# Conditional residual chain, one core: another order of the preamble's loads, bias copies and PSUM banks

**Profile.** How to read it: one execution, slowest core, us unless ns; L and a number is a source line. 1 busy time by engine, 2 the same in 40 slices (tenths; PEclk the granted TensorE clock), 3 DMA queues, 4 the chain that set the end, 5 groups by cost and what they waited for, 6 DMA issues and landing times.

```text
span 500.2 us, 17847 instructions
## 1 busy us (share of the span) xinstructions
PE 485.1 (97%) x7968; PEld 478.3 (96%) x7968; DVE 336.5 (67%) x415; ACT 279.6 (56%) x417; POOL 154.6 (31%) x148
## 2 busy tenths in 40 slices
PE   5996999999999999999999999999999999999996
PEld 4885999999999999999999999999999999999995
DVE  1836777876666666877667676777767677777423
ACT  4551355555665555655666555565566555565544
POOL 3843432232414343322414243423324133320110
PEclk9998899999999999999999999999999999999998
DMA  8682856577766565567765646656676646552224
GB/s 312 240 276 60 267 170 193 181 211 214 212 196 192 156 177 181 167 207 211 212 212 172 195 143 196 196 175 199 212 211 199 211 122 179 174 191 74 86 86 169
DMA packets 38252, 93.01 MB, mean 186 GB/s; under 512 B 3856, under 2 KB 24600, under 8 KB 34208
## 3 DMA queue, kind: packets, MB, share of 16 engines
q1 hardware_dynamic: 38032, 91.34, 58.4%
q10 hardware_dynamic: 144, 0.52, 0.3%
HBM read 54.10 MB, written 37.75 MB: 184 GB/s over the span
## 4 chain that ended last, share of the span: by engine, by line
PE 96%; DVE 2%; DMA 1%; issue 0%; ACT 0%; DVEq 0%; ACTq 0%
PE cv_ps L477 56%; PE aux_ps L457 19%; PE aux_ps L500 14%; PE cv_ps L404 2%; PE cv_ps L417 1%; DMA m_rep<-in_net_dram 1%; PE cv_ps L500 1%; DVE x_lo L730 0%; DVE x_lo L743 0%; PE aux_ps L361 0%; PE aux_ps L428 0%; PE cv_ps L437 0%; DVE x_hi L737 0%; ACT L578 0%; PE cv_ps L361 0%
## 5 line engine op out<-in xcount | busy, mean ns | idle before, releaser
L477 PE MATMUL cv_ps<-x_hi,conv_lo 32*128 32x512 f32 x1536 | 254.9, 392 | 0.0
L477 PE MATMUL cv_ps<-x_lo,conv_hi 32*128 32x512 f32 x1536 | 254.8, 391 | 0.0
L477 PE MATMUL cv_ps<-x_hi,conv_hi 32*128 32x512 f32 x1536 | 254.2, 390 | 0.0
L750 DVE SCALAR_TENSOR_TENSOR x_lo<-cv_ps,d_all,x_hi 128x512 fp32r<-128x512 f32 x128 | 92.7, 751 | 125.3 <-ACT x_hi L604 124.6
L614 ACT ACTIVATE y_all<-aux_ps,e_all 128x512 f32<-128x512 f32 x124 | 83.9, 689 | 124.7 <-PE aux_ps L500 121.6
L477 PEld LDWEIGHTS cv_ps<-x_lo,conv_hi 32*128 32x128 f32 x1536 | 137.7, 184 | 0.5 <-issue 0.3
L477 PEld LDWEIGHTS cv_ps<-x_hi,conv_lo 32*128 32x128 f32 x1536 | 137.7, 184 | 0.2
L477 PEld LDWEIGHTS cv_ps<-x_hi,conv_hi 32*128 32x128 f32 x1536 | 137.5, 184 | 0.2
L604 ACT ACTIVATE x_hi<-cv_ps,d_all 128x512 fp32r<-128x512 f32 x128 | 88.2, 689 | 58.4 <-PE cv_ps L477 55.3
L457 PE MATMUL aux_ps<-x_hi,a_hi 32*128 32x512 f32 x512 | 96.9, 398 | 4.5 <-DVE x_lo L730 4.5
L457 PE MATMUL aux_ps<-x_lo,a_hi 32*128 32x512 f32 x512 | 96.5, 394 | 0.0
(11 more groups left out here) (101 smaller groups left out, 487.9 us busy)
## 6 DMA issues: line engine op xcount, KB each, us to landing
x_sb<-in_x_dram SPq DMA_DIRECT2D x31, 1024.0 KB, 6.6
out_dram<-y_all SPq DMA_DIRECT2D x62, 512.0 KB, 7.4
a_rep<-a_pairs SPq DMA_DIRECT2D x64, 128.0 KB, 7.2
m_rep<-m_pairs SPq DMA_DIRECT2D x64, 128.0 KB, 7.0
a_pairs<-a_all SPq DMA_DIRECT2D x1, 1920.0 KB, 7.3
m_pairs<-m_all SPq DMA_DIRECT2D x1, 1792.0 KB, 12.5
m_all<-in_mix_dram SPq DMA_DIRECT2D x2, 512.0 KB, 5.9
x_sb<-in_x_dram SPq DMA_DIRECT2D x2, 512.0 KB, 7.3
```

The source lines that it names most:

```text
L477: mm = pe.matmul(cv_ps[:, g, :], w[rows(g), j, :], a[n % 2][rows(g), q, s:s + T], start=(i == 0), stop=(i == steps - 1))
L750: nc.vector.scalar_tensor_tensor(x2_lo[n % 2][:, g, :], cv_ps[:, g, :], d_all[:, n, g:g + 1], x2_hi[n % 2][:, g, :].bitcast(F32), ALU.add, ...
```

**Timings so far.**

| what | us |
|---|---|
| median of 3 runs | 501.07 (500.84 to 501.55) |
| profiled execution, its own time | 502.02 |
| span of the profile | 500.2 |
| PE busy | 485.1 (97%) |
| VectorE busy | 336.5 (67%) |
| ScalarE busy | 279.6 (56%) |
| mean granted TensorE clock | 0.99 |

**Computes.**

```python
def cond1x1(x, embedding, W0, b0, W1, b1, W2, b2, weight, bias_k):      # layers L0, L2, L3
    h = gelu(embedding @ W0 + b0)
    h = gelu(h @ W1 + b1)
    att = softmax(h @ W2 + b2)                                          # (32, 8)
    agg_w = einsum('bk,koi->boi', att, weight[..., 0])                  # a 128x128 matrix per batch
    agg_b = att @ bias_k
    return einsum('boi,bih->boh', agg_w, x) + agg_b[:, :, None]

def conv(x, c, weight, c_weight, bias):                                 # layer L1: 9 taps, 4 groups
    out = conv_general_dilated(x, weight, padding=[(4, 4)], feature_group_count=4)
    return out + (c @ c_weight.T)[:, :, None] + bias[None, :, None]

x = x + cond1x1(x, cond_128, L0...)     # x is (32, 128, 2048) f32
x = x + conv(x, cond_128, L1...)
x = x + cond1x1(x, cond_128, L2...)
x = x + cond1x1(x, cond_128, L3...)
```

**Modification.**

- `mix[:, 0]` goes third on SyncE's queue, ahead of `consts`, in place of ScalarE's queue.
- The mixture rounds take three pairs of PSUM banks in turn in place of two, so a round waits for the copies of the third round before it, not of the second.
- The three networks' hidden layers have a bank each, and each gelu waits for its own network's matmul alone.
- `d_ps` and `c0_ps` move to other banks; one warming matmul ahead of the rounds goes; `bias_0` stands ahead of the first quad product.
- VectorE copies `e_all` behind x1's low part of batch 0 and the split of x of batch 1; ScalarE's wait for it moves down to its first use.

```diff
+        MIX_RING = 3
         def mix_bank(n, half):
-            return prep_ps[(2 * n + half) % RING]
+            return (*prep_ps, aux_ps[:, 2, :], aux_ps[:, 3, :])[2 * (n % MIX_RING) + half]
...
-        h_ps = [[cv_ps[:, h, 0:B]] + [aux_ps[:, 2 + h, B * n:B * (n + 1)] for n in range(NL - 1)] for h in range(2)]
+        h_ps = [[cv_ps[:, h, 0:B]] + [aux_ps[:, 2 * h + n, 0:B] for n in range(NL - 1)] for h in range(2)]
-        d_ps = aux_ps[:, 3, 96:96 + G * B].rearrange("p (g n) -> p g n", g=G)
+        d_ps = aux_ps[:, 1, 128:128 + G * B].rearrange("p (g n) -> p g n", g=G)
-        c0_ps = aux_ps[:, 2, 256:256 + B]
+        c0_ps = aux_ps[:, 1, 256:256 + B]
...
             sp.dma_start(net_sb[:, N_W1:], net[:, N_W1:]).then_inc(net2_loaded, DMA)
+            sp.dma_start(mix_f[0], mix[:, 0]).then_inc(mix_loaded[0], DMA)
             sp.dma_start(consts_sb[:], consts).then_inc(consts_loaded, DMA)
...
             def bias_d():
                 pe.wait_ge(bias_loaded, 2 * DMA)
+                pe.wait_ge(att_t_ready, 1)
...
             def mixture(n):
-                wait(pe, mix_out_v, n - 1)
-                wait(pe, mix_out_a, n - 1)
+                wait(pe, mix_out_v, n + 1 - MIX_RING)
+                wait(pe, mix_out_a, n + 1 - MIX_RING)
...
             def bias_0():
-                pe.wait_ge(att_t_ready, 1)
...
             attention()
-            warm(1)
             for n in range(MIXES):
                 mixture(n)
             bias_d()
+            bias_0()
             quad_product(0)
-            bias_0()
...
             def gelu(layer, n):
-                act.wait_ge(h_made[layer], NL if n else 1)
+                act.wait_ge(h_made[layer], n + 1)
...
-            act.dma_start(mix_f[0], mix[:, 0]).then_inc(mix_loaded[0], DMA)
...
-            act.wait_ge(e_out, 1)
             for n in range(B):
...
+                if n == 1:
+                    act.wait_ge(e_out, 1)
...
-            dve.wait_ge(e_made, 1)
-            nc.vector.tensor_copy(e_all[:], e_ps).then_inc(e_out, 1)
             dve.wait_ge(bias_out, 2)
             x1_out(0)
             split_x(1, 0)
             split_x(1, 1)
+            dve.wait_ge(e_made, 1)
+            nc.vector.tensor_copy(e_all[:], e_ps).then_inc(e_out, 1)
```

**Estimate beforehand.** TensorE, 97% busy, was taken to bound the kernel, so a head start in the preamble should pass through nearly whole. Terms of -8.8 us in all, with 0.4 us against, gave a forecast of 492.7 us, between 489.5 and 496.0.

**Effect.** Run time went down by 1.6%.

The changed kernel takes 493.48 us (median of 4 runs, 491.73 to 494.37), the kernel before 501.31 us beside it (500.84 to 501.70): a ratio of 0.984, 95% interval 0.9811 to 0.9869. It is 7.8 us, or 1.6%, faster. The profiled execution took 493.25 us; its span is 491.5 us, 8.7 us shorter than before. The 8.7 are more than the 7.8 between the medians because the execution profiled before took 502.02 us, which is 0.7 above its kernel's median.

What follows compares the result with a forecast made beforehand.

Steps and rivals of the forecast that it cites:

- The wait shrinks by 4.0 us: TensorE's two waits for batch 1's split, 3.00 and 1.51 us: moving e_all's copy behind leaves 0.5 us, -4.0 us.
- The clock gives back 2.5 us: Behind that wait, 6.2 us at the lower clock cost about 3 us; without idle time -2.5 us was counted.
- Without the idle time the clock most likely stays at 2.4 GHz: Step behind the wait for the split: no idle time, so most likely full clock; counted as -2.5 us.
- The rounds gain 1.2 us: Mixture rounds: a third pair of banks lets copies overlap, 0.89 us a round becomes about 0.77, -1.2 us over ten.
- The dropped matmul gains 0.5 us, loads and gelus 0.6: Preamble: the 0.80 us warming matmul goes, -0.5; gelus wait for their own matmul, net's first load has no rival, -0.6.
- Layer 0 of batch 2 waits 0.4 us for VectorE's next split: Set against the gain: layer 0 of batch 2 may wait for a split so far covered by the slow clock, 0.4 us.
- The way to a slower kernel: Consts land behind first-layer weights, or the clock stays low through the rounds; later stages wait for loads: about 503 us; slower 0.04.

**Why the prediction was right.**

The forecast was 492.7 us, between 489.5 and 496.0; the kernel takes 493.48. The main cause of the gain is the place of one small copy. VectorE runs its program in order, and the copy of the result's bias, 0.19 us long, waited 8.67 us for TensorE's matmuls of that bias while x1's low part and the split of batch 1 stood behind it, for which TensorE then waited in turn. With that copy moved and nothing else, the kernel took 495.39 us where the kernel before took 501.62 (ratio 0.9862, interval 0.9835 to 0.9890). With everything else changed and the copy left in its place it took 498.55 us (0.9928, 0.9902 to 0.9953). By the medians the two parts are worth 6.2 and 3.1 us, 9.3 in all, where the whole change took off 7.8; by the spans of the profiled executions, 6.2 and 2.7 us, 8.9 in all, where it took off 8.7. So they add up to within some 1.5 us.

That the sum came out so near is in part luck, since its errors cancel: the clock's term was 1.4 us too large, the term for the dropped matmul, the loads and the gelus 1.0 us too small, and 0.4 us that were set against them never came.

Point by point:

- **The wait shrinks by 4.0 us.** Right, a little less: from 3.00 and 1.51 us to 0.87, 3.6 us. The prediction left 0.5 us of wait. What it did not see is that GpSimd splits the next batch's matrix in just that time: VectorE's cast took 1.10 us in place of 0.68, its subtraction 2.19 in place of 1.22. The trace before has the same two lengths, 1.10 and 2.18 us, beside another of GpSimd's splits, so it could have been read there. With GpSimd held back until VectorE was done, they took 0.69 and 1.22 us and the wait was gone. The Trainium skill's page "SBUF — State Buffer", section "SBUF: two separate sides", says that VectorE and GpSimd share one pair of ports as an exclusive lock: a GpSimd instruction, or a VectorE instruction of certain kinds (one with two SBUF inputs is among them), has it to its end, and the other is blocked; the trace agrees that they hold each other up, and shows it as longer instructions on both (GpSimd's cast 1.34 us beside VectorE, 0.61 alone).
- **The clock gives back 2.5 us.** Right in mechanism, mis-sized. That the idle time lowers the clock, and that this costs time, was shown by filling the waits of the kernel before with spare matmuls and leaving all else: granted clock 1.00 throughout, the stretch from the second half of layer 0 of batch 1 to layer 0 of batch 2 took 9.88 us in place of 12.52, and the kernel 499.61 us in place of 501.26. In the changed kernel the same stretch took 11.43 us: behind the 0.87 us of wait that was left, the clock stood for some 3.4 us at the lower level, and 1.1 us came back and not 2.5. What failed is the step "Without the idle time the clock most likely stays at 2.4 GHz". Idle time was left, and even without any the clock can fall: in the profiled run with the load order changed alone it fell for 3.4 us at about 29 us, while TensorE was busy without a gap; why is open. How often the changed kernel meets such a fall differs by execution: the mean granted clock of its span was 0.994 (the profiled one) and 0.990 in two of four runs, 0.998 and 0.999 in the others, where the kernel before had 0.986 to 0.993 in all of 45 runs. With GpSimd held back the clock stayed at 1.00 in the profiled execution and its span was 489.7 us, but one of its four runs had 0.990; that this kernel is faster is not settled by its times (491.84 us against 493.48, with intervals that overlap).
- **The rounds gain 1.2 us.** Right in mechanism, but the size differs by execution. With three pairs of banks VectorE's copies follow one another 0.72 us apart without a wait, where they lay 0.89 apart. In the profiled executions 12 rounds took 10.17 us in place of 11.63, 1.46 us less. Two other kernels with the same rounds gained far less, though: 11.31 us with the copy of the result's bias put back, 11.24 with GpSimd held back, where the five profiled kernels with two pairs of banks took 11.38 to 11.71. In those two the rounds' groups of matmuls followed one another 0.43 us apart for over 5 us, and only then 0.24 apart; in the changed kernel's profile the slow pace held for about 3 us, and for 2 to 3.5 where the warming matmul still stood. The profile's clock reads 1.00 in all of these stretches, so what set the slow pace isn't shown. Neither the third pair of banks nor the dropped matmul was run alone.
- **The dropped matmul gains 0.5 us, loads and gelus 0.6.** Too small: the first round starts 2.08 us earlier. The load order is the larger half, and the prediction hardly counted it: without the mixture weights on ScalarE's queue the network's first weights landed 2.8 us after their issue and not 4.9. By itself this order brought the first matmul 2.11 us forward, the first round 1.05 us, and the kernel to 500.50 us (501.62 before); the rest was lost to consts, a small load that GpSimd needs for the mixture weights: it came later and held VectorE's cast of them, which stands ahead of the softmax. Of the other 1.03 us the traces of these two kernels put 0.64 ahead of the softmax, which began at 8.04 us in place of 8.68 because consts landed sooner, though the order of loads is the same. The other 0.39 lie between the softmax and the first round, where the dropped matmul had stood. The gelus gave this chain nothing: the logits were done at 6.6 us, and the softmax still waited for the cast until 8.04. The Trainium skill's page "DMA: Bandwidth & Descriptors", section "Queues, rings and completion order", says that each DMA engine takes packets from its queues in turn; the later landing beside a second queue agrees with it.
- **Layer 0 of batch 2 waits 0.4 us for VectorE's next split.** Not seen: no such wait stands in the trace of the changed kernel.
- **The way to a slower kernel** (consts land late, or the clock stays low through the rounds) had something in it on both counts: consts did become the load that sets the softmax, and in two of the three profiled kernels without the warming matmul the rounds kept their slow pace over 2 us longer. But this cost a part of what the loads and the rounds gained, not more.

What stays open: 0.6 us of the span's gain, behind the start of layer 0 of batch 2, are not put down to anything. They are no more than the profiled kernels differ by there: in all eight this stretch took between 439.3 and 440.1 us.

**What to carry to other kernels.**

In an engine's program in order, look for the small instruction with the long wait in front of it, and for what stands behind it that needs nothing of it: here 0.19 us of copying held 7.8 us of work that TensorE needed. Count the clock apart from the idle time, give nothing for it where some idle time will be left, and look at the granted clock of all runs and not of the profiled one alone; and before you call a wait gone, look at what the other engines do in that very stretch, since GpSimd beside VectorE made the same two instructions 1.6 and 1.8 times as long. A preamble's gain passes through to the end when the main loop holds TensorE without a gap: from the start of layer 0 of batch 2 to the end the two kernels differ by 0.6 us in 440. And an early stretch that one trace shows shorter should be looked up in the traces of the other kernels that have it: the rounds gained 1.46 us in one and 0.3 to 0.4 in two more.

**What the runs showed of the hardware.**

With only the bias copy moved, TensorE stood still for 1.44 us inside the convolution of batch 0, with nothing to wait for that the profile shows (PE's timeline):
```profile
49.75 0.46 PE L477 MATMUL cv_ps<-x_lo,conv_hi 32*128 32x512 f32 x3
51.65 0.42 PE L477 MATMUL cv_ps<-x_lo,conv_hi 32*128 32x512 f32 x1 [1.44 <-issue]
```
Its weight loads stopped as well, for 1.87 us, and the DMA engines were full, with a transfer of the queue that brings instructions among them (DMA queues of the same kernel, 49 to 50.2 us: packets, MB, share):
```profile
q1 hardware_dynamic: 429, 0.44, 102.6%
q8 instruction: 1, 0.02, 5.0%
```
That TensorE waited for its own instructions behind that traffic would fit, but was not tried, and a trace speaks against its being enough: from 49 to 52 us of the changed kernel the DMA engines were as full (108.3%), one such transfer fell there too, and TensorE was busy all the time. The Trainium skill's page "Runtime: NRT & Kernel Launch", section "Instruction fetch mechanics", says that an engine fetches its instructions in blocks through a DMA queue of its own, mostly hidden; no run here shows a wait for them for certain. The other profiled runs show no such idle stretch there, the changed kernel's included.

The clock fell to its lower level behind TensorE's idle time, and not behind it alone. In the kernel before it stood there for some 6.8 us behind the waits of 3.00 and 1.51 us, for 3.4 us when the first wait was filled down to 1.66 us, and not at all when both were filled whole; in the changed kernel for 3.4 us behind a wait of 0.87 us. With the load order changed alone it fell for 3.4 us more between 29 and 33 us, where PE's busy time has no gap.
